# A small vision tower on Trainium2: one inverse for both softmax sets, a table load moved behind PSUM copies, and rows copied ahead of LayerNorm 3's statistics

## The chip, the cores and the metric

One Trainium2 chip; the kernel runs on all 8 of its cores. Each core takes 8 of the 64 images, so nothing is exchanged between cores. The metric is the device time in microseconds of the slowest core.

## The reference

Each image of 4 x 96 x 96 is cut into 9 patches of 32 x 32, so a core holds T = 72 tokens. Cut to what matters:

```python
# tokens: two layernorms around a projection of 4096 values to 192
h = layernorm(layernorm(patches, ln1) @ W_proj + b_proj, ln2)
# differential attention, 12 heads of 16, over the 9 tokens of an image
n = (h - mean(h)) / sqrt(var(h) + eps)
q, k = n @ Wq, n @ Wk            # two maps each
v = n @ Wv
out = softmax(q0 k0 / 4) v - exp(lambda) * (softmax(q1 k1 / 4) v)
h = h + out @ Wo + bo
# feed-forward, weights mixed over three widths and three ratios
n = (h - mean(h)) / sqrt(var(h) + eps)
h = h + gelu(n @ W0.T + b0) @ W1.T + b1
```

## The kernel before, in words

Each engine has its own list of instructions, written out by hand (one function for each of SyncE, GpSimd, ScalarE, VectorE and TensorE); an engine works through its list in order and the lists meet only in semaphores. `x.wait_ge(s, n)` in a list holds everything behind it on that engine until semaphore s has come to n.

**Projection.** x and the 3 MB of W_proj come in pieces over SyncE's queue. TensorE multiplies 32 slices of 128 rows as they land, with extra matmuls on zeros between them (`keep_warm`). VectorE scales x by LayerNorm 1's gain; ScalarE, GpSimd and VectorE make the squares and sums of its statistics. LayerNorm 2 and the statistics of the next one follow on VectorE and ScalarE.

**Attention.** The heads are in two sets t = 0, 1 of six (HJ), with two maps each. The 72 tokens are four groups (TG) of 18 (TU), each on a strip of 32 partitions. TensorE makes keys, queries, scores of both sets (`scores`, L740) and the turned values (L749). VectorE takes the maximum of each set and subtracts it (L564, L569), ScalarE makes the exponential of each set (L414), VectorE sums it (`sums`, L574, 128 x 216 elements to 128 x 12), inverts the sums (`inverse`, L578), multiplies by the sign and exp(lambda) of each map (`signed`, L582) and multiplies the exponentials by that (`weighted`, L588, result pw). Its order is: sums 0, inverse 0, signed 0, sums 1, weighted 0, inverse 1, signed 1, weighted 1. In the same stretch TensorE multiplies values by the output weights (`values`, L766, 16 passes, results in four PSUM banks VW_PS), then turns pw of set 0 and of set 1, adding the two maps on the way (`turn_weights`, L774 and L776). Each float32 matmul shows as two passes. ScalarE, behind the second exponential, asks for the Sqrt table (`table`, L355: a load, then a one-element use), copies the four banks to vw (L421), and copies the turned set 1 to pT (L424); VectorE copies the turned set 0 (L607). TensorE then forms the attention output and adds it to h in PSUM, first with set 0, then with set 1 (L789). The result, with a 193rd column for the mean, is h1.

**LayerNorm 3 and feed-forward.** The rows are used without the mean taken out (weights are centred), and the inverse standard deviation is put in behind the first layer. So h1 goes two ways. As rows: VectorE copies its two halves to hn2 (L613, L614); TensorE, behind a bias matmul (L795) and one keep-warm matmul (L643), turns them (`turn`, L704), and VectorE and ScalarE copy the two results to hT2 (L618, L427). As a scale: VectorE makes statistics (L612) and aggregates them (L616); ScalarE takes the root (`deviation`, L360); VectorE inverts it (L620) and puts it on a diagonal (L623, rdiag2); TensorE spreads it over all partitions (L825, RROW2); VectorE copies it to rrow2 (L627) and multiplies each of six slices of the first layer's result by it (L630, pre). ScalarE applies gelu (L432), behind its own table load. TensorE's list is: the turns, h1 into the output's bank (L801), the mean (L802), the first layer (L808) for slice 0 and half of slice 1, the scale (L825), the rest of the first layer and the second layer (L817). VectorE takes the mean off (L634) and SyncE writes the result.

The mean's matmul writes to the bank that held h1. GpSimd masks W1 behind pw of set 1 (L348).

Of the kernel before, what the change touches and what calls it, by code (L numbers as in the profile page):

```python
# [14 lines left out]

# [1 line left out]

# [11 lines left out]
P = 128  # L31
# [49 lines left out]
def build_program():  # L81
# [19 lines left out]
    def sb(name, shape, dt=F32):  # L101
        return ctx.enter_context(nc.sbuf_tensor(name, shape, dt))

    def sem(name):
        return ctx.enter_context(nc.semaphore(name))

    with ctx:
# [71 lines left out]
        hT2 = sb("hT2", [KH, 2, P])  # L179
        gT = sb("gT", [P, MT, T])  # L180
        res = sb("res", [T, HID])
        warm = sb("warm", [1, 2])

        ps = ctx.enter_context(nc.psum_tensor("ps", [P, 8, 512], F32))
        Y = ps[:, 0, :]
# [14 lines left out]
        def tokens(v):  # L200
# [29 lines left out]
        wo_mean, wo_ok, bo_mean, bo_ok, hn_mean = (sem("wo_mean"), sem("wo_ok"), sem("bo_mean"), sem("bo_ok"),  # L230
                                                   sem("hn_mean"))
        pT_ps, pT_ok, h1_ps, mean_ps = sem("pT_ps"), [sem("pT_ok0"), sem("pT_ok1")], sem("h1_ps"), sem("mean_ps")

        w0_ok, w1_ok, b0_ok, bias_ok = sem("w0_ok"), sem("w1_ok"), sem("b0_ok"), sem("bias_ok")
        hn2_ok, h2T_ps, h2T_ok = sem("hn2_ok"), sem("h2T_ps"), [sem("h2T_ok0"), sem("h2T_ok1")]
# [8 lines left out]
        @block.sync  # L244
        def _(sp):

            def patches(c):
                sp.dma_start(xall[c][:, :], x_d[XAT[c]:XAT[c + 1]].rearrange("(p f) -> p f", p=P)).then_inc(x_in[c], 16)  # L248

            def weights(*pieces):  # L250
                for w in pieces:
                    k0, k1 = WP[w]
                    sp.dma_start(wp[:, k0 * HID:k1 * HID], w_d[k0 * P * HID:k1 * P * HID]  # L253
                                 .rearrange("(p f) -> p f", p=P)).then_inc(w_in[w], 16)

            patches(0)
            weights(0, 1, 2)
            patches(1)
            weights(3, 4)
            patches(2)  # L260
            weights(5, 6)
            patches(3)
            weights(7, 8, 9)
            sp.wait_ge(w_in[5], 16)
            sp.dma_start(wqkv[:, :, :], wqkv_d).then_inc(wqkv_in, 16)
            sp.dma_start(w0[:, :, :], w0_d).then_inc(w0_in, 16)
            sp.dma_start(wo[:, :, :], wo_d).then_inc(wo_in, 16)
            sp.dma_start(w1[:, :, :], w1_d).then_inc(w1_in, 16)
            sp.wait_ge(res_ok, 1)
            sp.dma_start(out_d, res[:, :]).then_inc(out_done, 16)  # L270
            sp.wait_ge(out_done, 16)
# [78 lines left out]

        @block.scalar
        def _(act):
            def table(func):

                act.activation(warm[0:1, 1:2], warm[0:1, 0:1], func).then_inc(act_step, 1)  # L355

            def deviation(i, r, bias):

                act.wait_ge(var_ok, i + 1)
                act.activation(sm[0:r, 8 * i + 4:8 * i + 5], sm[0:r, 8 * i + 3:8 * i + 4], ACT.Sqrt,  # L360
                               bias=bias).then_inc(std_ok, 1)
# [53 lines left out]

            for t in range(2):
                weights(t)
            table(ACT.Sqrt)
            for i in range(TG):
                act.wait_ge(vw_ps, i + 1)  # L420
                act.activation(vw[:, 2 * i:2 * i + 2, :].rearrange("p u d -> p (u d)"), VW_PS[i][0:JK, :],  # L421
                               ACT.Copy).then_inc(vw_ok, 1)
            act.wait_ge(pT_ps, 2)
            act.activation(pT[:, 1, :], PT_PS[1][0:JK, :], ACT.Copy).then_inc(pT_ok[1], 1)  # L424
            deviation(2, P, eps[:, :])
            act.wait_ge(h2T_ps, 2)
            act.activation(hT2[:, 1, :], HT_PS[1], ACT.Copy).then_inc(h2T_ok[1], 1)  # L427
            table(ACT.Gelu_apprx_tanh)
            act.wait_ge(b0_ok, 1)
            for m in range(MT):  # L430
# [5 lines left out]
        def _(dve):  # L436
# [136 lines left out]
                dve.wait_ge(ex_ok, t + 1)  # L573
                return mark(dve.tensor_reduce(rs[:, t], ex[:, t], AX_X, ALU.add))  # L574

            def inverse(t, after):
                dve.wait_ge(dve_step, after)
                return mark(dve.reciprocal(rs[:, t], rs[:, t]))  # L578

            def signed(t, after):  # L580
                dve.wait_ge(dve_step, after)
                return mark(dve.tensor_tensor(rs[:, t], rs[:, t], map_sign[:, t], ALU.mult))  # L582

            def weighted(t, after):

                dve.wait_ge(dve_step, after)
# [7 lines left out]
            max1 = maximum(1)  # L594
            turned_values(1)
            less_maximum(1, max1)
            sum0 = sums(0)
            inv0 = inverse(0, sum0)
            dve.wait_ge(sign_ok, 1)
            sign0 = signed(0, inv0)  # L600
            sum1 = sums(1)
            weighted(0, sign0)
            inv1 = inverse(1, sum1)
            sign1 = signed(1, inv1)
            weighted(1, sign1)
            dve.wait_ge(pT_ps, 1)
            dve.tensor_copy(pT[:, 0, :], PT_PS[0][0:JK, :]).then_inc(pT_ok[0], 1)  # L607


            dve.wait_ge(h1_ps, 1)  # L610

            stats = mark(dve.bn_stats(sm[:, 36:42], H1_PS[:, 0:HID]))  # L612
            dve.tensor_copy(hn2[:, 0:KH], H1_PS[:, 0:KH]).then_inc(hn2_ok, 1)  # L613
            dve.tensor_copy(hn2[:, KH:HM], H1_PS[:, KH:HM]).then_inc(hn2_ok, 1)  # L614
            dve.wait_ge(dve_step, stats)
            dve.bn_aggr(sm[:, 18:20], sm[:, 36:42]).then_inc(var_ok, 1)  # L616
            dve.wait_ge(h2T_ps, 1)
            dve.tensor_copy(hT2[:, 0, :], HT_PS[0]).then_inc(h2T_ok[0], 1)  # L618
            dve.wait_ge(std_ok, 3)
            recip = mark(dve.reciprocal(sm[:, 21:22], sm[:, 20:21]))  # L620
            dve.wait_ge(dve_step, recip)
# [15 lines left out]
        def _(pe):  # L637
# [161 lines left out]

            middle = sel_back[:, :, :].rearrange("p u i -> p (u i)")  # L800
            pe.matmul(FO_PS[0:T, 0:HID], middle, hn2[:, 0:HID], start=False, stop=False)  # L801
            pe.matmul(MEAN_PS, middle, hn2[:, HID:HM], start=True, stop=True).then_inc(mean_ps, 1)  # L802

            def first_layer(m, k):
# [108 lines left out]
```

## Time and profile before

| what | us |
|---|---|
| runs of the kernel | 50.64 and 53.42, median 52.03 |
| the profiled execution | 50.68 |
| its span on the slowest core (6) | 49.1 |
| spans of the eight cores | 47.5 to 49.1 |
| busy in the span: TensorE / VectorE / ScalarE / GpSimd | 40.5 / 23.7 / 17.9 / 21.3 |
| granted clock of TensorE, all cores | 0.995 to 1.000 |

The span runs from the first to the last instruction of a core; the execution's own time is 1.58 us longer. Times of rows count from the span's start on core 6. The order of events is the same on the other cores, shifted by when their share of x has landed. A timeline row gives start and duration of an instruction (or of a run of like ones, with its count); a matmul's end is modelled, and matmuls overlap.

### The profile page before, as it was taken

How to read it: one execution, taken by the hardware profiler on the slowest of the kernel's cores; microseconds unless marked ns; L12 is line 12 of the kernel's file. 1: busy time of each engine (PE TensorE's matmuls, PEld its weight loads, DVE VectorE, ACT ScalarE, POOL GpSimd, SP SyncE). 2: the span in 40 equal slices, each digit the busy share in tenths (PEclk: the TensorE clock that was granted, in tenths of full speed). 3: DMA queues.
4: the chain of work that ended last, by engine and by line, in shares of the span. 5: the costliest groups of instructions: out<-in, count | busy, mean ns of one | idle time of the engine just before them, and what ended most of it. 6: DMA issues, size and time to landing. Idle time of an engine off the chain costs nothing.

```text
span 49.1 us, 1033 instructions; the slowest of 8 cores (47.5 to 49.1 us)
## 1 busy us (share of the span) xinstructions
PE 40.5 (82%) x278; PEld 28.4 (58%) x278; DVE 23.7 (48%) x76; ACT 17.9 (36%) x44; POOL 21.3 (43%) x47
## 2 busy tenths in 40 slices
PE   0499978931999999299779999999999999999900
PEld 0233335810939857095544449997988537999600
DVE  0823900008306916922666875785987236363030
ACT  0069200005005006200452039990399806968000
POOL 2203973008716825877660008995460990000000
PEclk9999999999999999999999999999999999999999
DMA  0388979999999988999998100000000000000001
GB/s 0 50 273 256 104 213 281 285 295 312 323 284 297 278 246 271 275 248 245 228 260 284 37 0 0 0 0 0 13 7 0 0 0 0 0 0 0 0 0 45
DMA packets 2597, 6.64 MB, mean 135 GB/s; under 512 B 306, under 2 KB 992, under 8 KB 2592
## 3 DMA queue, kind: packets, MB, share of 16 engines
q1 hardware_dynamic: 2580, 6.58, 48.1%
q8 instruction: 2, 0.03, 0.3%
q14 instruction: 3, 0.02, 0.2%
q10 hardware_dynamic: 12, 0.01, 0.0%
HBM read 6.53 MB, written 0.06 MB: 134 GB/s over the span
## 4 chain that ended last, share of the span: by engine, by line
PE 48%; DMA 24%; SPq 11%; DVE 5%; issue 5%; ACT 1%; DVEq 0%; ACTq 0%
DMA xall<-x 24%; SPq L253 8%; PE ps L643 6%; PE ps L808 6%; PE ps L720 6%; PE ps L766 5%; PE ps L817 4%; PE ps L661 3%; SPq L248 3%; PE ps L740 2%; PE ps L789 2%; DVE xsum L467 2%; PE ps L704 2%; PE ps L749 2%; PE ps L666 2%
## 5 line engine op out<-in xcount | busy, mean ns | idle before, releaser
L661 PE MATMUL ps<-wp,xg 128*98 128x192 f32 x64 | 12.5, 337 | 0.8 <-DMA wp<-w_patch 0.6
L643 PE MATMUL ps<-zeros 128*128 128x512 bf16 x28 | 9.8, 460 | 3.6 <-DVE zeros L445 1.9
L661 PEld LDWEIGHTS ps<-wp,xg 128*98 128x98 f32 x64 | 10.0, 168 | 3.8 <-issue 3.7
L457 DVE TENSOR_TENSOR xg<-xall 128x576 f32<-128x576 f32 x4 | 3.0, 759 | 10.7 <-DMA xall<-x 10.7
L292 POOL TENSOR_TENSOR xadd<-xall 128x288 f32<-128x288 f32 x4 | 4.9, 1225 | 5.9 <-DMA xall<-x 5.9
L643 PEld LDWEIGHTS ps<-zeros 128*128 128x128 bf16 x28 | 2.9, 110 | 7.9 <-issue 7.1
L368 ACT ACTIVATE xsq<-xall 128x576 f32<-128x576 f32 x4 | 2.9, 733 | 12.3 <-DMA xall<-x 12.2
L355 ACT ACT_TABLE_LOAD x4 | 5.1, 1283 | 3.0 <-DVE warm L451 2.9
L333 POOL TENSOR_TENSOR w<-w,co_e 96x384 f32<-96x384 f32 (+3 forms) x6 | 3.5, 612 | 4.1 <-DVE rdiag L522 4.1
L808 PE MATMUL ps<-hT,w 96*128 96x128 f32 x24 | 3.1, 280 | 0.0
L348 POOL TENSOR_TENSOR w<-w,co_e 128x288 f32<-128x288 f32 (+1 forms) x3 | 2.4, 828 | 1.6 <-DVE pw L588 1.6
L469 DVE TENSOR_REDUCE xsum<-xsq 128x72 f32<-128x576 f32 x4 | 3.0, 746 | 0.1
L720 PE MATMUL ps<-hT,wqkv_sb 96*128 96x128 f32 x24 | 2.9, 277 | 0.0
L766 PE MATMUL ps<-wo_c,vz 96*108 96x193 f32 x16 | 2.9, 331 | 0.0
L808 PEld LDWEIGHTS ps<-hT,w 96*128 96x128 f32 x24 | 2.8, 192 | 0.0
L720 PEld LDWEIGHTS ps<-hT,wqkv_sb 96*128 96x128 f32 x24 | 2.8, 192 | 0.0
L339 POOL TENSOR_TENSOR vz<-vT,xall 96x216 f32<-96x216 f32 x4 | 2.1, 552 | 1.2 <-DVE vT L548 1.2
L766 PEld LDWEIGHTS ps<-wo_c,vz 96*108 96x108 f32 x16 | 2.5, 173 | 0.1
L292 POOL TENSOR_TENSOR xadd<-xadd 128x144 f32<-128x144 f32 x4 | 2.0, 488 | 0.6
L817 PE MATMUL ps<-w,gT 128*72 128x192 f32 x12 | 2.1, 326 | 0.0
L432 ACT ACTIVATE gT<-pre,b_c 128x72 f32<-128x72 f32 x6 | 1.8, 349 | 0.6 <-DVE pre L630 0.4
L297 POOL COPY xg<-xall 128x64 f32<-128x64 f32 x1 | 0.8, 827 | 2.8 <-DMA xall<-x 2.8
(124 smaller groups left out, 54.7 us busy)
## 6 DMA issues: line engine op xcount, KB each, us to landing
wp<-w_patch SPq DMA_DIRECT2D x6, 384.0 KB, 10.8
wp<-w_patch SPq DMA_DIRECT2D x4, 192.0 KB, 8.9
wqkv_sb<-wqkv SPq DMA_DIRECT2D x1, 720.0 KB, 8.4
xall<-x SPq DMA_DIRECT2D x2, 288.0 KB, 11.2
w<-w_fc SPq DMA_DIRECT2D x1, 576.0 KB, 9.9
w<-w_out SPq DMA_DIRECT2D x1, 576.0 KB, 10.6
xall<-x SPq DMA_DIRECT2D x1, 386.0 KB, 8.1
xall<-x SPq DMA_DIRECT2D x1, 320.0 KB, 3.3
```

The costliest lines, as they stand in the source:

```text
L253: sp.dma_start(wp[:, k0 * HID:k1 * HID], w_d[k0 * P * HID:k1 * P * HID] .rearrange("(p f) -> p f", p=P)).then_inc(w_in[w], 16)
L292: step(pool.tensor_tensor(half, have[:, 0:k], have[:, k:2 * k], ALU.add))
L333: pool.tensor_tensor(v, v, co_w0[0:KH, :, s:s + 1].to_broadcast([KH, 2, b - a]), ALU.mult).then_inc(w0_ok, 1)
L355: act.activation(warm[0:1, 1:2], warm[0:1, 0:1], func).then_inc(act_step, 1)
L457: dve.tensor_tensor(xg[:, k0:k1, 0:T], xr[c], gain[:, k0:k1].unsqueeze(2).to_broadcast([P, XK, T]), ALU.mult).then_inc(xg_ok, 1)
L469: dve.tensor_reduce(xsum[:, c, 1, :], xsq[:, c].rearrange("p a t b -> p t a b"), AX_XY, ALU.add).then_inc(sum_sq_ok, 1)
L643: pe.matmul(WARM_PS, zeros[:, 0:P], zeros[:, :], start=True, stop=True)
L661: last = pe.matmul(Y[0:ROWS, 0:HID], xg[:, k, :], wp[:, k * HID:(k + 1) * HID], start=(k == 0), stop=(k == NK - 1), skip_group_check=True)
L720: last = pe.matmul(dst, wqkv[:, k, c0 + g * P:c0 + (g + 1) * P], hT[:, k, :], start=(k == 0), stop=(k == 1))
L766: last = pe.matmul(VW_PS[i][0:JK, j * HM:(j + 1) * HM], vz[:, 2 * i + j].rearrange("d j k -> d (j k)"), wo_c[:, 2 * i // TG, :], start=Tru ...
L808: last = pe.matmul(FC_PS[m % len(FC_PS)], w0[:, k, m * P:(m + 1) * P], hT2[:, k, :], start=(k == 0), stop=(k == 1))
L817: return pe.matmul(FO_PS[0:T, 0:HID], gT[:, m, :], w1[:, m, :], start=False, stop=(m == MT - 1))
```

## The change

There are three parts. First, VectorE makes the sums of both softmax sets, then one reciprocal and one sign product over both (128 x 24), then the two weighted products. Second, ScalarE copies vw and pT of set 1 first and asks for the Sqrt table behind that; its copy of the second half of hT2 comes ahead of the standard deviation instead of behind it. Third, VectorE copies h1's rows to hn2 ahead of the statistics, and the aggregation of the statistics goes behind the copy of hT2's first half; a new semaphore, h1_used, says that the statistics have read h1, and TensorE waits for it ahead of the mean's matmul, which writes to the same bank. The one-element uses of the tables get a column each.

```diff
@@ ScalarE
             def table(func):
 
-                act.activation(warm[0:1, 1:2], warm[0:1, 0:1], func).then_inc(act_step, 1)
+                at = next(tables)
+                act.activation(warm[0:1, at:at + 1], warm[0:1, 0:1], func).then_inc(act_step, 1)
...
             for t in range(2):
                 weights(t)
-            table(ACT.Sqrt)
             for i in range(TG):
                 act.wait_ge(vw_ps, i + 1)
                 act.activation(vw[:, 2 * i:2 * i + 2, :].rearrange("p u d -> p (u d)"), VW_PS[i][0:JK, :],
                                ACT.Copy).then_inc(vw_ok, 1)
             act.wait_ge(pT_ps, 2)
             act.activation(pT[:, 1, :], PT_PS[1][0:JK, :], ACT.Copy).then_inc(pT_ok[1], 1)
-            deviation(2, P, eps[:, :])
+            table(ACT.Sqrt)
             act.wait_ge(h2T_ps, 2)
             act.activation(hT2[:, 1, :], HT_PS[1], ACT.Copy).then_inc(h2T_ok[1], 1)
+            deviation(2, P, eps[:, :])
             table(ACT.Gelu_apprx_tanh)
@@ VectorE
-            sum0 = sums(0)
-            inv0 = inverse(0, sum0)
+            sums(0)
+            sum1 = sums(1)
+            dve.wait_ge(dve_step, sum1)
+            inverse = mark(dve.reciprocal(rs[:, :], rs[:, :]))
             dve.wait_ge(sign_ok, 1)
-            sign0 = signed(0, inv0)
-            sum1 = sums(1)
-            weighted(0, sign0)
-            inv1 = inverse(1, sum1)
-            sign1 = signed(1, inv1)
-            weighted(1, sign1)
+            dve.wait_ge(dve_step, inverse)
+            signed = mark(dve.tensor_tensor(rs[:, :], rs[:, :], map_sign[:, :], ALU.mult))
+            weighted(0, signed)
+            weighted(1, signed)
...
             dve.wait_ge(h1_ps, 1)
 
-            stats = mark(dve.bn_stats(sm[:, 36:42], H1_PS[:, 0:HID]))
             dve.tensor_copy(hn2[:, 0:KH], H1_PS[:, 0:KH]).then_inc(hn2_ok, 1)
             dve.tensor_copy(hn2[:, KH:HM], H1_PS[:, KH:HM]).then_inc(hn2_ok, 1)
-            dve.wait_ge(dve_step, stats)
-            dve.bn_aggr(sm[:, 18:20], sm[:, 36:42]).then_inc(var_ok, 1)
+            dve.bn_stats(sm[:, 36:42], H1_PS[:, 0:HID]).then_inc(h1_used, 1)
             dve.wait_ge(h2T_ps, 1)
             dve.tensor_copy(hT2[:, 0, :], HT_PS[0]).then_inc(h2T_ok[0], 1)
+            dve.wait_ge(h1_used, 1)
+            dve.bn_aggr(sm[:, 18:20], sm[:, 36:42]).then_inc(var_ok, 1)
             dve.wait_ge(std_ok, 3)
@@ TensorE
             pe.matmul(FO_PS[0:T, 0:HID], middle, hn2[:, 0:HID], start=False, stop=False)
+            pe.wait_ge(h1_used, 1)
             pe.matmul(MEAN_PS, middle, hn2[:, HID:HM], start=True, stop=True).then_inc(mean_ps, 1)
```

## Rows read from the trace of the kernel before

**Rows 1.** Page, part 4: the chain that ended last, by engine

```profile
PE 48%; DMA 24%; SPq 11%; DVE 5%; issue 5%; ACT 1%; DVEq 0%; ACTq 0%
```

**Rows 2.** Timeline, VectorE, softmax: start us, us, engine, line, operation, out<-in

```profile
35.46 0.36 DVE L574 TENSOR_REDUCE rs<-ex 128x12 f32<-128x216 f32 x1
35.93 0.23 DVE L578 RECIPROCAL rs<-rs 128x12 f32<-128x12 f32 x1
36.26 0.22 DVE L582 TENSOR_TENSOR rs<-rs,map_sign 128x12 f32<-128x12 f32 x1
36.41 0.36 DVE L574 TENSOR_REDUCE rs<-ex 128x12 f32<-128x216 f32 x1
36.69 0.37 DVE L588 TENSOR_TENSOR pw<-ex,rs 128x216 f32<-128x216 f32 x1
...
37.58 0.38 DVE L588 TENSOR_TENSOR pw<-ex,rs 128x216 f32<-128x216 f32 x1
```

**Rows 3.** Timeline, ScalarE, softmax to h1

```profile
36.04 1.28 ACT L355 ACT_TABLE_LOAD   x1
...
37.44 1.58 ACT L421 ACTIVATE vw<-ps 108x386 f32<-108x386 f32 x4
38.93 0.25 ACT L424 ACTIVATE pT<-ps 108x128 f32<-108x128 f32 x1
```

**Rows 4.** Chain that ended last, in order of time

```profile
37.84 0.22 PE ps L776 x2
```

**Rows 5.** Timeline, TensorE and its weight loads (PEld), softmax to h1

```profile
38.08 0.26 PEld L774 LDWEIGHTS ps<-ident,pw 128*108 128x108 f32 x2 [0.22 <-issue]
...
38.38 0.38 PE L776 MATMUL ps<-ident,pw 128*108 128x128 f32 x2
...
39.43 0.52 PE L789 MATMUL ps<-vw,pT 108*18 108x193 f32 x8 [0.20 <-ACT pT L424]
```

**Rows 6.** Timeline, VectorE, LayerNorm 3

```profile
40.08 0.37 DVE L612 BATCH_NORM_STATS2 sm<-ps 128x6 f32<-128x192 f32 x1 [1.62 <-PE ps L789]
40.36 0.24 DVE L613 COPY hn<-ps 128x96 f32<-128x96 f32 x1
...
40.68 0.17 DVE L616 BATCH_NORM_AGGREGATE sm<-sm 128x2 f32<-128x6 f32 x1
41.14 0.28 DVE L618 COPY hT<-ps 96x128 f32<-96x128 f32 x1 [0.28 <-PE ps L704]
41.34 0.16 DVE L620 RECIPROCAL sm<-sm 128x1 f32<-128x1 f32 x1
41.68 0.26 DVE L623 TENSOR_SCALAR rdiag<-sel_back,sm 128x72 f32<-128x72 f32 x1 [0.18 <-DVE sm L620]
```

**Rows 7.** Timeline, ScalarE, LayerNorm 3 and first gelu

```profile
40.95 0.29 ACT L360 ACTIVATE sm<-sm,eps 128x1 f32<-128x1 f32 x1 [1.77 <-DVE sm L616]
41.29 0.27 ACT L427 ACTIVATE hT<-ps 96x128 f32<-96x128 f32 x1
...
43.49 2.01 ACT L432 ACTIVATE gT<-pre,b_c 128x72 f32<-128x72 f32 x6 [0.41 <-DVE pre L630]
```

**Rows 8.** Timeline, TensorE and its weight loads (PEld), LayerNorm 3

```profile
40.35 0.39 PE L643 MATMUL ps<-zeros 128*128 128x512 bf16 x1
...
40.71 0.29 PEld L704 LDWEIGHTS ps<-ident,hn 128*96 128x96 f32 x2 [0.27 <-issue]
...
41.54 0.74 PEld L808 LDWEIGHTS ps<-hT,w 96*128 96x128 f32 x6
...
42.31 0.34 PE L825 MATMUL ps<-rdiag,ones 128*128 128x72 f32 x2
```

**Rows 9.** Windows: us, busy of PE, PEld, DVE, ACT, POOL (instructions), clock, DMA share, GB/s

```profile
19.40:20.70 1.30, 0.40 (x3) 0.11 (x2) 1.30 (x3) 0.58 (x2) 1.16 (x2) 1.00 1.16 325
42.30:46.70 4.40, 4.36 (x34) 3.82 (x32) 1.48 (x7) 2.59 (x8) 0.00 (x0) 1.00 0.00 0
```

More of the change, by code:

```diff
@@ L18 @@
+import itertools
 from contextlib import ExitStack
@@ L181, in build_program @@
         res = sb("res", [T, HID])
-        warm = sb("warm", [1, 2])
+        warm = sb("warm", [1, 5])
         ps = ctx.enter_context(nc.psum_tensor("ps", [P, 8, 512], F32))
@@ L232, in build_program @@
         pT_ps, pT_ok, h1_ps, mean_ps = sem("pT_ps"), [sem("pT_ok0"), sem("pT_ok1")], sem("h1_ps"), sem("mean_ps")
+        h1_used = sem("h1_used")
         w0_ok, w1_ok, b0_ok, bias_ok = sem("w0_ok"), sem("w1_ok"), sem("b0_ok"), sem("bias_ok")
@@ L352, in _ @@
         def _(act):
+            tables = itertools.count(1)
             def table(func):
-                act.activation(warm[0:1, 1:2], warm[0:1, 0:1], func).then_inc(act_step, 1)
+                at = next(tables)
+                act.activation(warm[0:1, at:at + 1], warm[0:1, 0:1], func).then_inc(act_step, 1)
             def deviation(i, r, bias):
@@ L574, in sums @@
                 return mark(dve.tensor_reduce(rs[:, t], ex[:, t], AX_X, ALU.add))
[L576 to L582, printed above, removed]
             def weighted(t, after):
```

## The prediction

> **What bounds the kernel now.** I read the chain that ended last first. Almost half of the span is TensorE and a quarter the load of x [rows 1]; with the load over, the rest of the chain is TensorE's instruction order with three short looks at other engines. The change touches two stretches of it: from the softmax to the attention output h1 (35.2 to 39.9 us on core 6, the slowest) and from h1 to the row scale of LayerNorm 3 (39.9 to 42.3). Behind that, from 42.3 to 46.7, the windows show TensorE busy for 4.36 of 4.40 us [rows 9]: whatever moves the scale's matmul moves the end by the same amount, since nothing behind it has slack to give up. So the question is only when RROW2's matmul (L825, at 42.31) [rows 8] starts. I then took the timelines of VectorE, ScalarE and TensorE there, one instruction at a time, and read which start stands about 0.1 behind which end.
>
> Hand-overs, from those rows: an end to the next dependent start on VectorE 0.11 (sum ends 35.82, reciprocal 35.93) [rows 2]; VectorE's end to TensorE's weight load 0.12 (pw of set 1 ends 37.96, load 38.08) [rows 2, 5]; VectorE's to ScalarE 0.10 (40.85 to 40.95) and ScalarE's to VectorE 0.10 (41.24 to 41.34) [rows 6, 7]. Two VectorE instructions that wait for nothing follow each other at 0.28 where the first has 216 elements (36.41 to 36.69) [rows 2].
>
> **Part 1, the inverses.** Removed: one reciprocal (0.23) and one sign product (0.22), with a hand-over each. Before, pw of set 0 ended at 37.06 and that of set 1 at 37.96 [rows 2]. After: the sums of set 1 need the second exponential, done when the table load starts at 36.04 [rows 3], so they start near 36.12 instead of 36.41 and end at 36.48. Reciprocal 36.59 to 36.82, sign 36.93 to 37.15, pw 0 37.26 to 37.63, pw 1 (0.28 later, 0.38 long) 37.54 to 37.92. I take 24 elements at the price of 12; the difference in length between 216 and 12 elements, 0.36 against 0.23, makes 12 more worth under 0.01. So set 1 comes 0.04 earlier, and set 0 comes 0.57 later. TensorE turned set 0 without any wait before, its result complete at 38.06, then waited for set 1 and completed it at 38.76, 0.80 behind the end of pw 1 [rows 4, 5]. After, it first waits for set 0: complete at 37.63 + 0.80 = 38.43. Set 1 is four more passes at 0.11 (two passes of L776 took 0.22 in the chain, 37.84 to 38.06 [rows 4], so four take 0.44): complete at 38.87, 0.11 later than before. The saved instructions were off the path and the delayed ones are now on it.
>
> **Part 2, ScalarE empties PSUM first.** The table load (1.28 from 36.04) ended at 37.32 and the four copies to vw ran from 37.44, at 0.37 each, until pT of set 1 started at 38.93 [rows 3]. The transposed set 1 was there at 38.76, so by a hand-over of 0.10 ScalarE was late by only 0.07. With the load moved behind, the copies follow the values' matmuls and are done by about 38.0; pT 1 starts at 38.87 + 0.10 = 38.97 and the second group of h1 (L789, 0.50 behind that start: 38.93 to 39.43 [rows 3, 5]) at 39.47. **h1: 0.04 late.** The bounds: -0.33 if TensorE isn't held up by pw 0 (turned at 38.50, copied at 38.60), +0.37 if the whole delay of set 0 (38.43 against 38.06) reaches h1. I take +0.04, worked from rows at every step. W1's masking on GpSimd starts behind pw 1 as before, so it doesn't move.
>
> The Sqrt load now starts behind pT 1, at about 39.24, and with its first use ScalarE is free at 39.24 + 1.28 + 0.12 = 40.64. It is wanted at 41.16, so 0.5 us cover it. The Gelu load comes behind the standard deviation now (about 41.75 instead of 41.6), is over with its first use near 43.15, and the first gelu, at 43.49 before [rows 7], is wanted at 43.76 by the sum below. Both cost nothing; if a load grew by d, the excess over 0.5 would be the price.
>
> **Part 3, rows copied ahead of the statistics.** Before, the statistics (issue to issue 0.28: 40.08 to 40.36) stood ahead of the copies [rows 6], and TensorE's weight load for the first turn started at 40.71, 0.11 behind the first copy's end at 40.60 [rows 6, 8]. After, the first copy starts at 40.12. The keep-warm matmul ahead of the turn starts at 40.39; 512 columns at full clock (2.4 GHz) are 0.21 us, so the turn can start at 40.60 to 40.61 instead of 40.74: here TensorE, not the copy, sets the start. Bounds: 40.51 (the copy alone) and 40.78 (the modelled end of the keep-warm matmul, with h1's shift). hT2's first copy stands 0.40 behind the turn (40.74 to 41.14): now 41.01 to 41.29. The first layer begins 0.12 behind its end (41.42 to 41.54 before [rows 6, 8]), so at 41.41: 0.13 early, and it would reach L825 at 42.18.
>
> But the aggregation has gone behind that copy. It follows at 0.17 (two copies took the 0.32 from 40.36 to 40.68 [rows 6]; an instruction behind hT2's copy would be as close): 41.17 to 41.34, against 40.68 to 40.85. Standard deviation 41.44 to 41.73 (ScalarE's hT2 copy, 0.55 behind the turn, starts at 41.16 and is ahead of it). Reciprocal 41.83 to 41.99. The diagonal, 0.18 behind it and 0.26 long [rows 6]: 42.17 to 42.43. Weight load 0.12 behind, matmul 0.03 behind that: **42.58**. Before, the diagonal ended at 41.94, and L825 was not waiting for it [rows 6, 8]. Now it is late by 0.40 against 42.18, and by 0.27 against 42.31. What was slack in the order of before is spent. The new wait of TensorE for the statistics, ahead of the mean's matmul, costs nothing: statistics start near 40.44 and end by 40.81, the matmul behind them comes past 41. The mean's copy on VectorE stays behind the diagonal and nobody waits for it.
>
> **Sum.** -0.13 from the earlier turn (h1's +0.04 in it), +0.40 wait for the scale: +0.27. The profiled execution took 50.68 us, 49.1 of span and 1.58 around it, which nothing here touches. 50.68 + 0.27 = **50.95 us**. It agrees with the faster of the two runs shown (50.64); the median of 52.03 is only the middle between that and 53.42, 5% apart with no change in code.
>
> One rule of the Trainium skill speaks against part 2. Row first: the load takes 1.28 us, and the next instruction starts 0.01 to 0.02 behind its end (the first use of the table lies between 37.32 and 37.44 [rows 3]). "ScalarE: Activation LUTs", What ACT_TABLE_LOAD costs, gives about 1283 ns for it and about 1380 ns of drain besides. If the drain were paid at the new place, ScalarE would be free at 42.02, L825 would start near 43.36, and the time be 51.7. The row decides for me, since it shows no second part of that size.
>
> **Rivals.** (B) h1 comes early after all: pw 0 doesn't hold TensorE and all the ScalarE delay goes, h1 0.33 early instead of 0.04 late, 50.95 - 0.37 = 50.6. For it: ScalarE did hold pT 1. Against: the 0.12 from pw 1 to the weight load. (C) The turn doesn't start earlier, since TensorE's queue needs the keep-warm matmul drained: everything behind is 0.17 later, 51.1. For it: 40.35 + 0.39 is 40.74, exactly the turn's start. Against: the load at 40.71 stands just where the copy's hand-over puts it. (D) The other side: a moved table load costs twice its row (2.56) at the new place. It decides from 1.8 us on; ScalarE would be free at 41.92, 0.76 later than wanted, L825 near 43.3, and the time 51.7 or somewhat over, slower by 2%. (E) TensorE now stands still for about 0.40 before L825; if the granted clock fell from its upper level (2.4 GHz) to the lower (1.2) there, the 4.36 busy us behind could double: 55. Against: from 19.4 to 20.7 TensorE was busy for 0.40 of 1.30 us and the clock granted stayed 1.00 [rows 9]. (F) Over 1 us is gained somewhere; all favourable bounds together make 0.5 below the run of before, so I see no mechanism.
>
> **How the numbers follow.** The sum 0.58, B 0.18, C 0.12, D 0.03, E 0.05, F 0.04. A measurement of this kernel tells about 2% from no change (1.0 us): the sum, B and C lie within it. Faster 0.04, same 0.88, slower 0.08. The likeliest case's own range is 50.7 to 51.3. For 8 in 10 the low end is 50.2 (h1 0.33 early, -0.37, and the scale in time, -0.40, from 50.95), the high end 52.1: all bounds unfavourable make 51.5, D 51.7, and a median as uneven as the one shown (52.03) lies in it.
>
> **What would show it.** In the profile after: pw 0 about 0.6 later and pw 1 hardly earlier, counted from the exponentials; a wait of TensorE before turning set 0; pT 1 on ScalarE right behind TensorE and not behind vw; the turn 0.13 to 0.2 closer to h1; L825 waiting for the diagonal (VectorE L623 as its releaser) by about 0.4; TensorE without a break behind it. Wrong if L825 stands closer to h1 than 2.36 us (39.95 to 42.31), or if the time is under 50.4 or over 51.5.

## The result, and the profile after

Over 42 runs of the changed kernel and 41 of the one before, the median went from 51.24 to 51.49 us; the ratio is 1.0113, with an interval of 1.0083 to 1.0143. The medians are over all runs, while the ratio leaves out those in a slower state that runs of either kernel fall into, so the two need not agree. By the ratio the change makes the kernel 1.1% slower (0.57 us of 51, by the interval 0.4 to 0.7), less than the 2% that I had set as the bound of "no change". I had forecast +0.27 us: the direction came out, the size is about twice that.

The rows are of core 1 of the profiled execution (span 49.4 us, clock granted 1.00), the slowest of those with an undisturbed clock: core 3, at 50.8, had a clock of 0.966. The span says little about so small a change, since x lands at other moments on each core and in each execution (on the eight cores of the kernel before, the second softmax exponential starts anywhere from 34.02 to 35.64). So I compare one stretch: from the start of the second softmax exponential on ScalarE to the start of the last VectorE instruction, res. In the timelines of the kernel before, core 6, these are

```profile
35.64 0.38 ACT L414 ACTIVATE ex<-ex 128x216 f32<-128x216 f32 x1 [0.42 <-DVE ex L569]
...
46.84 0.41 DVE L634 TENSOR_SCALAR res<-ps,sm 72x192 f32<-72x192 f32 x1 [1.79 <-PE ps L817]
```

and of the changed kernel, core 1, the exponential is in a fence below and res is

```profile
47.10 0.41 DVE L631 TENSOR_SCALAR res<-ps,sm 72x192 f32<-72x192 f32 x1 [1.79 <-PE ps L815]
```

Before, the stretch is 46.84 - 35.64 = 11.20 us, after 47.10 - 35.45 = 11.65, and on the eight cores of either execution it differs by 0.02 at most. **The change costs 0.45 us in this stretch.** The experiments below put 0.33 of it down to the third part, where TensorE comes to wait for the scale, and 0.13 to the first, where it comes to wait for set 0; the second part gives back 0.03. All times "from the exponential" below are counted so.

VectorE in the softmax, timeline (start us, duration us, engine, line, operation, out<-in):

```profile
35.93 0.38 DVE L579 TENSOR_REDUCE rs<-ex 128x12 f32<-128x216 f32 x1 [0.29 <-ACT ex L419]
36.41 0.30 DVE L597 RECIPROCAL rs<-rs 128x24 f32<-128x24 f32 x1
36.82 0.18 DVE L600 TENSOR_TENSOR rs<-rs,map_sign 128x24 f32<-128x24 f32 x1
37.11 0.68 DVE L585 TENSOR_TENSOR pw<-ex,rs 128x216 f32<-128x216 f32 x2
```

It answers to [rows 2]. The sums of set 1 start at 35.93, 0.48 from the exponential instead of 0.77: as forecast, 0.3 earlier. The one reciprocal takes 0.30, where I had taken the 0.23 of 12 elements. The weighted products start at 1.66 from the exponential; pw 0 had started at 1.05 before. The second of them, seen alone, is

```profile
37.41 0.38 DVE L585 TENSOR_TENSOR pw<-ex,rs 128x216 f32<-128x216 f32 x1
```

so pw 1 starts at 1.96 from the exponential, where it had started at 1.94. The joint inverse makes set 0 0.6 later, and set 1 no earlier.

ScalarE from the exponential to h1:

```profile
35.45 0.38 ACT L419 ACTIVATE ex<-ex 128x216 f32<-128x216 f32 x1 [0.42 <-DVE ex L574]
...
38.83 0.28 ACT L428 ACTIVATE pT<-ps 108x128 f32<-108x128 f32 x1 [0.81 <-PE ps L773]
39.13 1.28 ACT L360 ACT_TABLE_LOAD   x1
40.42 0.20 ACT L360 ACTIVATE warm<-warm 1x1 f32<-1x1 f32 x1
```

Against [rows 3], no table load stands ahead of the vw copies, and yet pT of set 1 starts at 3.38 from the exponential; before it was 3.29. The load takes 1.28 again and its first use begins 0.01 behind its end; with that first use ScalarE is done at 40.62, 0.37 us before its next copy starts. "ScalarE: Activation LUTs" of the Trainium skill, What ACT_TABLE_LOAD costs, puts 1380 ns of drain beside the load; no row here shows it, so the trace decides.

TensorE from turning the weights to the second layer:

```profile
37.64 0.44 PE L771 MATMUL ps<-ident,pw 128*108 128x128 f32 x2 [0.21 <-DVE pw L585]
...
38.95 0.94 PE L786 MATMUL ps<-vw,pT 108*18 108x193 f32 x16 [0.21 <-DVE pT L604]
...
40.51 0.38 PE L701 MATMUL ps<-ident,hn 128*96 128x128 f32 x2
...
41.33 0.91 PE L806 MATMUL ps<-hT,w 96*128 96x128 f32 x6
42.50 0.41 PE L823 MATMUL ps<-rdiag,ones 128*128 128x72 f32 x2 [0.27 <-DVE rdiag L620]
42.75 2.22 PE L806 MATMUL ps<-hT,w 96*128 96x128 f32 x18
44.81 2.12 PE L815 MATMUL ps<-w,gT 128*72 128x192 f32 x12
```

Against [rows 5, 8]: L771 (L774 before) waits for set 0 where it waited for nothing; the second group of h1 ends at 39.89, 4.44 from the exponential, instead of 4.31; the turn (L701) starts 0.62 behind that end instead of 0.79; and the scale's matmul (L823, L825 before) starts at 7.05 from the exponential instead of 6.67.

VectorE, then ScalarE, in LayerNorm 3:

```profile
40.01 0.26 DVE L609 COPY hn<-ps 128x96 f32<-128x96 f32 x1 [1.31 <-PE ps L786]
40.18 0.25 DVE L610 COPY hn<-ps 128x97 f32<-128x97 f32 x1
40.35 0.35 DVE L611 BATCH_NORM_STATS2 sm<-ps 128x6 f32<-128x192 f32 x1
40.89 0.29 DVE L613 COPY hT<-ps 96x128 f32<-96x128 f32 x1 [0.19 <-PE ps L701]
41.10 0.17 DVE L615 BATCH_NORM_AGGREGATE sm<-sm 128x2 f32<-128x6 f32 x1
41.76 0.16 DVE L617 RECIPROCAL sm<-sm 128x1 f32<-128x1 f32 x1 [0.49 <-ACT sm L365]
42.10 0.26 DVE L620 TENSOR_SCALAR rdiag<-sel_back,sm 128x72 f32<-128x72 f32 x1 [0.18 <-DVE sm L617]
```

```profile
40.99 0.27 ACT L431 ACTIVATE hT<-ps 96x128 f32<-96x128 f32 x1 [0.37 <-PE ps L701]
41.36 0.29 ACT L365 ACTIVATE sm<-sm,eps 128x1 f32<-128x1 f32 x1
```

Against [rows 6, 7]: both row copies are ahead of the statistics, hT2's first copy comes 0.06 earlier from the exponential, and the aggregation 0.61 later (5.65 instead of 5.04). Root, reciprocal and diagonal keep their distances. The diagonal ends at 42.36, and L823's row starts 0.14 behind.

The chain that ended last, in order of time, shows both new waits:

```profile
37.11 0.40 DVE pw L585
...
42.10 0.27 DVE rdiag L620
...
42.50 0.41 PE ps L823 x2
```

The chain runs through VectorE's pw to L771, and through the diagonal to L823. In the chain of before it was TensorE itself at both places: the values (L766) stood ahead of the first turn, and six passes of the first layer (41.59 to 42.48) ahead of L825. And the windows of the stretch up to L823 and behind it (busy time of PE, PEld, DVE, ACT, POOL with counts; clock; DMA share; GB/s):

```profile
37.40:42.50 5.10, 4.37 (x40) 3.05 (x40) 2.23 (x11) 3.65 (x7) 2.40 (x3) 1.00 0.00 0
42.50:47.00 4.50, 4.42 (x32) 3.88 (x32) 1.48 (x7) 2.48 (x8) 0.00 (x0) 1.00 0.00 0
```

TensorE is nearly as full behind the scale as it was [rows 9], and the granted clock stayed at 1.00, its upper level, across the wait of 0.4: rival E is out. Core 3's clock was low only between 20 and 28 us, ahead of the stretch, and its stretch too is 11.65.

### The profile page after: what moved, and what is told of

It reads as the page before. It is cut to its first block, busy times and chain, and to the rows that moved or that the text cites. A ratio compares the mean times of both kernels' runs of the same rounds, so it can differ in the third digit from the quotient of the medians.

```text
span 50.8 us, 1030 instructions; the slowest of 8 cores (48.6 to 50.8 us)
## 1 busy us (share of the span) xinstructions
PE 40.8 (80%) x278; PEld 29.3 (58%) x278; DVE 23.8 (47%) x74; ACT 18.3 (36%) x44; POOL 21.3 (42%) x47
## 2 busy tenths in 40 slices
DMA packets 2597, 6.64 MB, mean 131 GB/s; under 512 B 306, under 2 KB 992, under 8 KB 2592
## 3 DMA queue, kind: packets, MB, share of 16 engines
HBM read 6.53 MB, written 0.06 MB: 130 GB/s over the span
## 4 chain that ended last, share of the span: by engine, by line
PE 42%; DMA 24%; SPq 10%; DVE 10%; issue 7%; ACT 1%; DVEq 1%; ACTq 0%
DMA xall<-x 24%; PE ps L658 8%; SPq L255 7%; PE ps L640 6%; PE ps L717 5%; PE ps L806 4%; PE ps L815 4%; SPq L250 3%; PE ps L663 2%; PE ps L786 2%; DVE xsum L472 2%; DVE mx L569 1%; PE ps L771 1%; PE ps L701 1%; PE ps L737 1%
## 5 line engine op out<-in xcount | busy, mean ns | idle before, releaser
L658 PE MATMUL ps<-wp,xg 128*98 128x192 f32 x64 | 13.5, 357 | 1.8 <-POOL xg L299 1.2
L658 PEld LDWEIGHTS ps<-wp,xg 128*98 128x98 f32 x64 | 11.0, 180 | 4.3 <-issue 3.7
L640 PE MATMUL ps<-zeros 128*128 128x512 bf16 x28 | 9.2, 437 | 2.7 <-DVE zeros L450 1.9
L806 PE MATMUL ps<-hT,w 96*128 96x128 f32 x24 | 3.1, 280 | 0.0
L806 PEld LDWEIGHTS ps<-hT,w 96*128 96x128 f32 x24 | 2.8, 192 | 0.1
L663 PE MATMUL ps<-xsum,meanw 128*2 128x144 f32 x4 | 1.0, 352 | 1.8 <-DVE xsum L472 1.8
L815 PE MATMUL ps<-w,gT 128*72 128x192 f32 x12 | 2.1, 326 | 0.0
```

Source lines behind the costliest of these rows:

```text
L640: pe.matmul(WARM_PS, zeros[:, 0:P], zeros[:, :], start=True, stop=True)
L658: last = pe.matmul(Y[0:ROWS, 0:HID], xg[:, k, :], wp[:, k * HID:(k + 1) * HID], start=(k == 0), stop=(k == NK - 1), skip_group_check=True)
L806: last = pe.matmul(FC_PS[m % len(FC_PS)], w0[:, k, m * P:(m + 1) * P], hT2[:, k, :], start=(k == 0), stop=(k == 1))
L815: return pe.matmul(FO_PS[0:T, 0:HID], gT[:, m, :], w1[:, m, :], start=False, stop=(m == MT - 1))
```

## The experiments

The stretch from the exponential to res is the measure that tells parts apart. The runs' times carry the load of x, which spreads the slowest core by more than any part is worth; the intervals of the experiments, from 4 to 13 runs each, reach 0.4 to 1.1% to each side.

| kernel | h1 ends | scale's matmul | res | ratio to before (interval) |
|---|---|---|---|---|
| before | 4.31 | 6.67 | 11.20 | |
| changed | 4.44 | 7.05 | 11.65 | 1.0113 (1.0083 to 1.0143) |
| e1 inverses alone | 4.43 | 6.80 | 11.33 | 0.9979 (0.9912 to 1.0046) |
| e2 table alone | 4.27 | 6.64 | 11.17 | 1.0033 (0.9988 to 1.0079) |
| e3 rows alone | 4.31 | 6.93 | 11.53 | 0.9961 (0.9896 to 1.0026) |
| e4 changed, scale later | 4.44 | 7.06 | 11.20 | 0.9950 (0.9900 to 1.0000) |
| e5 changed, aggregation ahead | 4.43 | 6.78 | 11.37 | 1.0101 (1.0030 to 1.0171) |
| e6 as e4, old inverses | 4.28 | 6.91 | 11.06 | 0.9944 (0.9887 to 1.0000) |
| e7 changed, scale last | 4.44 | 8.18 | 12.23 | 1.0221 (1.0108 to 1.0335) |
| e8 as e6, interleaved | 4.02 | 6.64 | 10.78 | 0.9896 (0.9811 to 0.9980) |
| e10 as e8, aggregation ahead | 4.01 | 6.78 | 10.86 | 0.9950 (0.9892 to 1.0008) |
| e12 before, interleaved, table moved | 4.01 | 6.37 | 10.90 | 0.9939 (0.9890 to 0.9988) |

Times in us from the start of the second exponential, read in the timelines; cores of one execution agree to within 0.02.

**The parts one by one.** Each is the kernel before with a part of the diff shown ahead of the prediction; in short:

```diff
 e1, VectorE
-            (sums, inverse, signed, weighted of set 0, then of set 1, interleaved as before)
+            sums(0), sums(1), one reciprocal, one product, weighted(0), weighted(1)
 e2, ScalarE
-            table(ACT.Sqrt)
             (vw and pT copies)
+            table(ACT.Sqrt)
 e3, ScalarE
-            deviation(2, P, eps[:, :])
             (hT2's second copy)
+            deviation(2, P, eps[:, :])
 e3, VectorE
-            bn_stats, two copies to hn2, bn_aggr, hT2's first copy
+            two copies to hn2, bn_stats, hT2's first copy, bn_aggr
 e3, TensorE
+            pe.wait_ge(h1_used, 1)
```

> Only the first part of the change. I count from the start of the second softmax exponential to the start of the last VectorE instruction (res): 11.20 us in the kernel before, 11.65 in the changed one. Theory: the one inverse delays set 0's weights, TensorE waits for them, and h1 ends 0.13 late (4.44 instead of 4.31 from that exponential), all of which reaches the end: 11.33, ratio about 1.0025. Rival: ScalarE's place in the queue and not the inverse makes h1 late; then TensorE waits for set 0 here too, but pT of set 1 starts behind the vw copies as before (3.29) and the end stays at 11.20, ratio 1.000.

> Only the Sqrt table moved behind the PSUM copies; standard deviation ahead of hT2's copy as before. Theory: pT of set 1 starts 0.07 earlier (3.22 instead of 3.29 from the second exponential) and the load is hidden: 11.13 from exponential to res, ratio 0.999. Rival (a load costs twice its row there, or a drain stands behind it): the standard deviation starts late, by 0.5 us or more, and the end comes after 11.20, ratio 1.005 or more.

> The third part alone: rows copied ahead of the statistics, aggregation behind hT2's first copy, standard deviation behind ScalarE's copy; inverses and table as before. Theory: h1 ends at 4.31 as before, the turn starts 0.16 earlier, the scale's matmul waits for the diagonal and starts 0.25 later, and its weights are not loaded ahead (0.07 more): 11.20 + 0.32 = 11.52, ratio about 1.006. Rival: the rows gain and the loss is all in the softmax part: 11.05 to 11.20, ratio 0.997 to 1.000.

The stretch: 11.33, 11.17, 11.53, that is +0.13, -0.03, +0.33, together +0.43 of the 0.45. So the parts hardly touch each other. e1 and e3 come within 0.01 of their theory, and in e2 the load is hidden as expected (it gained 0.03 and not 0.07: pT's copy starts 0.06 earlier, but takes 0.28 instead of 0.25 with ScalarE idle ahead of it, and 0.03 arrives). The device times don't resolve it: the three ratios multiply to 0.997, against 1.011 for the whole change, and e3's interval even ends below the 1.006 that its stretch would make. So the size of the parts rests on the stretch alone, and that the 1.1% comes from the same places is argued from it, not shown by device times.

**Is the wait for the scale the loss of the third part?** e4 is the changed kernel with

```diff
+            first_layer(1, 1)
+            first_layer(2, 0)
             pe.wait_ge(rdiag2_ok, 1)
             pe.matmul(RROW2_PS, ...)
-            first_layer(1, 1)
+            first_layer(2, 1)
```

> The changed kernel with the scale's matmul (RROW2) moved behind two more half slices of the first layer, so that the diagonal is ready when TensorE comes to it. Theory (the wait for the scale is the loss of the third part): the matmul starts near 7.1 as before but with 4 more passes done ahead of it, and the end comes 0.4 earlier: 11.65 - 0.40 = 11.25, ratio about 1.001 against the kernel before. Rival: the row scale bounds the products on VectorE and the gelu chain behind it, TensorE waits there instead, and the end stays near 11.6, ratio 1.008 or more.

It came to 11.20. TensorE in e4, core 1:

```profile
42.43 0.40 PE L826 MATMUL ps<-rdiag,ones 128*128 128x72 f32 x2
42.67 1.10 PE L806 MATMUL ps<-hT,w 96*128 96x128 f32 x8
```

The matmul still starts as soon as the diagonal allows (7.06), but half slices stand in the place of the wait. With the wait filled, the earlier turn (0.17) pays for the delayed h1 (0.13). The 0.04 between them does not arrive, because TensorE comes to the scale just as the diagonal is ready and its weights are again not loaded ahead: L826 to the next L806 takes 0.24 (42.43 to 42.67), and 0.18 in the kernel before. e7 puts the matmul behind slice 4:

```diff
+            first_layer(1, 1)
+            for m in range(2, ahead):
+                first_layer(m, 0)
+                first_layer(m, 1)
             pe.wait_ge(rdiag2_ok, 1)
             pe.matmul(RROW2_PS, ...)
-            first_layer(1, 1)
-            for m in range(2, MT):
+            for m in range(ahead, MT):
```

> The changed kernel with the scale's matmul behind slice 4 of the first layer, the last place before a PSUM bank is used again. Theory: moving it later is free only until VectorE's product of slice 0 must free a bank for slice 5. The scale then starts near 8.2, the first product ends near 9.35, and TensorE stands still for about 1.1 before slice 5: 12.2 to 12.3 from exponential to res, ratio about 1.02. Rival: the products and gelus catch up behind it and the end is within 0.1 of the version with the scale behind half of slice 2 (11.20).

TensorE in e7, core 2:

```profile
43.22 0.34 PE L828 MATMUL ps<-rdiag,ones 128*128 128x72 f32 x2
44.45 0.69 PE L806 MATMUL ps<-hT,w 96*128 96x128 f32 x4 [0.89 <-DVE pre L627]
```

12.23: TensorE now stands still until VectorE's first product frees a bank (the last idle time named in the row). Free room for the scale's matmul ends between these two places.

**The other way round:** e5 leaves TensorE's order and puts the aggregation back ahead of hT2's copy on VectorE, and the root ahead of ScalarE's copy.

```diff
 VectorE
+            dve.wait_ge(h1_used, 1)
+            dve.bn_aggr(sm[:, 18:20], sm[:, 36:42]).then_inc(var_ok, 1)
             (hT2's first copy)
-            dve.wait_ge(h1_used, 1)
-            dve.bn_aggr(sm[:, 18:20], sm[:, 36:42]).then_inc(var_ok, 1)
 ScalarE
+            deviation(2, P, eps[:, :])
             (hT2's second copy)
-            deviation(2, P, eps[:, :])
```

> The changed kernel with the aggregation put back ahead of hT2's first copy (behind the statistics) and the standard deviation back ahead of ScalarE's copy. Theory: the aggregation starts near 5.36 from the second exponential instead of 5.65, hT2's first copy moves from 5.44 to 5.53, the diagonal is ready near 6.62, and the scale's matmul starts at about 6.76 instead of 7.05: exponential to res 11.29 (11.65 in the changed kernel, 11.20 before), ratio about 1.002 against before. Rival: the copy of the turned rows, now behind the aggregation, loses as much as the scale gains: 11.5 or more.

11.37, not 11.29: scale's matmul at 6.78, 0.02 behind what I worked out, but 4.59 from there to res instead of the 4.53 of before. I had left out that a matmul that waits for its semaphore has not loaded its weights ahead, though e3's expectation had it. The same price is in the changed kernel: L823 to the next L806 takes 0.25 (42.50 to 42.75) there, and in the kernel before, where L825 starts at 42.31 [rows 8], it takes 0.18:

```profile
42.49 2.22 PE L808 MATMUL ps<-hT,w 96*128 96x128 f32 x18
```

The expectation also has only one of two waits. ScalarE copies hT2's second half behind the root, at 40.45 on core 0, and TensorE, which starts the first layer at 40.50, comes to the scale only at 41.39: 0.89 later, where it had taken 0.74 before (41.57 to 42.31). Both waits end at about the same place here; e10 below shows the second by itself.

**Do the parts add up, and what is set 0 worth?** e6 is e4 with the inverses one by one as before; e8 is e6 with another order on VectorE:

```diff
             sum0 = sums(0)
             inv0 = inverse(0, sum0)
+            sum1 = sums(1)
             dve.wait_ge(sign_ok, 1)
             sign0 = signed(0, inv0)
-            sum1 = sums(1)
-            weighted(0, sign0)
             inv1 = inverse(1, sum1)
+            weighted(0, sign0)
             sign1 = signed(1, inv1)
             weighted(1, sign1)
```

> Table moved, rows ahead of the statistics, scale's matmul two half slices later, and the two sets' inverses one by one as before. Theory: the parts add up. The third part's turn gain (0.17) and the table's 0.03 are kept, and neither the delayed set 0 nor the wait for the scale is there: 11.20 - 0.17 = 11.03 from exponential to res, ratio 0.997 against before. Rival: with h1 earlier, the diagonal is still what TensorE waits for, and the end stays at 11.15 to 11.20.

> As the version with the old inverses, table moved, rows ahead and scale later, but with VectorE's softmax instructions interleaved: sums 0, inverse 0, sums 1, signed 0, inverse 1, weighted 0, signed 1, weighted 1. Theory: pw 0 is ready as early as before (about 1.46 from the second exponential), pw 1 near 1.96 instead of 2.32, TensorE turns set 1 right behind set 0, pT of set 1 starts at 2.96 instead of 3.23, h1 ends near 4.00: 11.03 - 0.27 = 10.76 from exponential to res, ratio about 0.991 against before. Rival: the first group of h1 or the fourth vw copy bounds h1 then, and less than 0.1 is gained.

11.06 and 10.78. VectorE in e8, core 0 (its second exponential starts at 35.03):

```profile
35.33 0.23 DVE L583 RECIPROCAL rs<-rs 128x12 f32<-128x12 f32 x1
35.52 0.38 DVE L579 TENSOR_REDUCE rs<-ex 128x12 f32<-128x216 f32 x1
35.81 0.16 DVE L587 TENSOR_TENSOR rs<-rs,map_sign 128x12 f32<-128x12 f32 x1
36.00 0.23 DVE L583 RECIPROCAL rs<-rs 128x12 f32<-128x12 f32 x1
36.14 0.34 DVE L593 TENSOR_TENSOR pw<-ex,rs 128x216 f32<-128x216 f32 x1
36.40 0.17 DVE L587 TENSOR_TENSOR rs<-rs,map_sign 128x12 f32<-128x12 f32 x1
36.67 0.38 DVE L593 TENSOR_TENSOR pw<-ex,rs 128x216 f32<-128x216 f32 x1
```

Between most instructions and the one that needs their result now stands another, which fills the hand-over: sums 1 starts while the first reciprocal runs. pw 0 starts at 1.11 (before 1.05) and pw 1 at 1.64 (before 1.94, changed kernel 1.96). TensorE turns both sets without a wait, and h1 ends 0.42 earlier than in the changed kernel. **In the stretch e8 beats both kernels**, before by 0.42 us and changed by 0.87; its new order alone is worth 0.28 (e6 against e8). Its device time is 0.9896 of before (0.9811 to 0.9980), from six runs only, and was not measured against the changed kernel. It keeps the moved table and the early rows, and drops the joint inverse. e12 is e2 with the diff of e8, so it has only the new order and the moved table:

> The kernel before with the interleaved order in the softmax and the table moved, and nothing of the third part (statistics ahead of the rows, scale in its old place). Theory: h1 ends near 4.01 instead of 4.31 from the second exponential, and nothing behind it changes: 10.91 from exponential to res (11.20 before, 10.78 with rows ahead and the scale later), ratio 0.994. Rival: with h1 earlier the Sqrt load or W1's masks on GpSimd bound the end, and it comes after 11.0.

10.90: 0.30 of the 0.42 come from these two, and 0.12 from rows ahead with the scale later. e10 is e8 with the diff of e5, and tries for the rest:

> The interleaved version with the aggregation back ahead of hT2's first copy and the standard deviation ahead of ScalarE's copy. Theory: in the interleaved version TensorE still waits a little for the diagonal (matmul at 6.64, 0.42 behind the diagonal's start, and 0.07 without its weights loaded ahead); with the diagonal 0.3 earlier that goes, and hT2's copy loses 0.02: 10.73 from exponential to res (10.78 in the interleaved version, 11.20 before), ratio about 0.991. Rival: hT2's copies lose more than 0.05 behind the aggregation and the root, and the end is at 10.8 or later.

It came to 10.86, so the rival holds. Timeline of e10, core 0:

```profile
41.70 0.29 DVE L623 COPY hT<-ps 96x128 f32<-96x128 f32 x1
...
41.87 0.29 ACT L365 ACTIVATE sm<-sm,eps 128x1 f32<-128x1 f32 x1 [0.46 <-DVE sm L621]
42.07 0.26 ACT L432 ACTIVATE hT<-ps 96x128 f32<-96x128 f32 x1
42.10 1.31 PEld L814 LDWEIGHTS ps<-hT,w 96*128 96x128 f32 x10
...
43.44 0.34 PE L834 MATMUL ps<-rdiag,ones 128*128 128x72 f32 x2
```

The aggregation is early, so the root is ready first on ScalarE and hT2's second half is copied behind it, from 42.07 to 42.33. The first layer's second matmul waits for that: L834 starts 1.31 behind the first L814, in e8 1.19 (40.48 to 41.67). So with the scale's matmul later, the change's order (copies first, aggregation and root behind them) is the better one: 10.78 in e8 against 10.86. With that matmul in its old place it is the worse one: 11.65 against the 11.37 of e5. The swaps on VectorE and on ScalarE were always run together, so what either is worth alone stays open.

**The mis-sized reciprocal.** e9 adds to the kernel before, in VectorE's wait for h1, two reciprocals and a product:

```diff
+            dve.reciprocal(ro[:, 0, 0:48], rq[:, 0:48])
+            dve.reciprocal(ro[:, 1, 0:96], rq[:, 0:96])
+            dve.tensor_tensor(ro[:, 2, 0:96], rq[:, 0:96], rq[:, 0:96], ALU.mult)
```

> The kernel before with three extra VectorE instructions on a tile of ones, in the 1.6 us in which VectorE waits for h1: reciprocals of 128x48 and 128x96 and a product of 128x96; their results are not used. Theory: a reciprocal costs about 0.006 us per element of a row (0.16 for 1, 0.23 for 12, 0.30 for 24), so 0.44 for 48 and 0.72 for 96, and the product of 96 about 0.26; that is why the one inverse over 24 elements was 0.07 longer than I took it. Rival: it costs per element what the sum does (0.36 for 216), so about 0.25 and 0.29, and the 0.30 of the 24 elements has another cause (its place behind a wait). The end stays at 11.20 from the second exponential either way, if all three fit in the gap.

VectorE in e9, core 4:

```profile
39.16 0.44 DVE L612 RECIPROCAL ro<-rq 128x48 f32<-128x48 f32 x1
39.52 0.69 DVE L613 RECIPROCAL ro<-rq 128x96 f32<-128x96 f32 x1
40.13 0.65 DVE L614 TENSOR_TENSOR ro<-rq 128x96 f32<-128x96 f32 x1
```

0.16 for one element of a row [rows 6], 0.23 for 12, 0.30 for 24 (the changed kernel), 0.44 for 48 and 0.69 for 96: 5 to 6 ns for each element. (The last two ran beside GpSimd, of which more below; from 12 to 24, without it, the slope is the same 6 ns.) Products of 24, 96 and 216 elements take 0.18, 0.25 (e11 below) and 0.38 (the changed kernel), about 1 ns for each. My figure for 12 more elements was no slope of either: it took the length of a sum over 216 and that of a reciprocal of 12. The two reciprocals of 12 take 0.23 and 0.21 in the kernel before, and one of 24 takes 0.30, so joining them saves the fixed part of one, 0.14, and nothing for the elements. "VectorE: DVE Perf Modes" of the Trainium skill (First, the fixed hardware budget) says that the reciprocal is an iterated divide with a repeat count of 8; a slope several times that of a product fits an iterated divide, and no run here counts the repeats.

The product of 96 took 0.65 instead of the 0.26 expected. e11 repeats it, with a copy from SBUF to SBUF, at the same place and behind the last product of the first layer:

```diff
+            dve.tensor_tensor(ro[:, 0, 0:96], rq[:, 0:96], rq[:, 0:96], ALU.mult)
+            dve.tensor_copy(ro[:, 1, 0:96], rq[:, 0:96])
             dve.wait_ge(h1_ps, 1)
...
+            dve.tensor_tensor(ro[:, 2, 0:96], rq[:, 0:96], rq[:, 0:96], ALU.mult)
+            dve.tensor_copy(ro[:, 3, 0:96], rq[:, 0:96])
             dve.wait_ge(fo_ok, 1)
```

> The kernel before with four extra VectorE instructions on a tile of ones whose results are not used: a product of two 128x96 SBUF tiles and a copy of one, once behind pT's copy, where GpSimd masks W1, and once behind the last product of the first layer, where GpSimd does nothing. In the run with the reciprocals such a product took 0.65 us beside GpSimd. Theory: two SBUF inputs on VectorE share something with GpSimd, so the product beside it takes about 0.6 and the one without it 0.25, and the copies 0.2 in both places. Rival: the 0.65 came from its place behind the long reciprocal, and both products take about 0.25.

VectorE in e11, core 2:

```profile
38.33 1.00 DVE L612 TENSOR_TENSOR ro<-rq 128x96 f32<-128x96 f32 x1
39.25 0.67 DVE L613 COPY ro<-rq 128x96 f32<-128x96 f32 x1
...
44.92 0.25 DVE L637 TENSOR_TENSOR ro<-rq 128x96 f32<-128x96 f32 x1
45.09 0.20 DVE L638 COPY ro<-rq 128x96 f32<-128x96 f32 x1
```

with GpSimd masking W1 on the same core (the first two of its three instructions):

```profile
38.06 1.15 POOL L350 TENSOR_TENSOR w<-w,co_e 128x576 f32<-128x576 f32 x1 [1.65 <-DVE pw L591]
39.17 0.68 POOL L350 TENSOR_TENSOR w<-w,co_e 128x288 f32<-128x288 f32 x1
```

Product 1.00 beside GpSimd and 0.25 without it, copy 0.67 and 0.20. The theory holds for the product, and is too narrow: the copy has one input and is slowed too. Their lengths go with GpSimd's instructions: the product ends at 39.33, 0.11 behind the end of GpSimd's first instruction, and the copy at 39.92, 0.07 behind the end of its second. On all eight cores of e11 it is the same. In e9 the product starts beside GpSimd's second instruction, the shorter one, and also ends 0.11 behind it (40.78 and 40.67 on core 4), so it takes 0.65.

Not every instruction is held so. In the kernel before, GpSimd makes vz while VectorE sums set 0:

```profile
35.40 1.06 POOL L339 TENSOR_TENSOR vz<-vT,xall 96x216 f32<-96x216 f32 x2 [0.62 <-DVE vT L548]
```

and that sum (35.46) takes 0.36 like the sum of set 1 (36.41) [rows 2]. The reciprocal of 48 in e9 is over while GpSimd's first instruction still runs. The stretch is 11.20 and 11.21 in e9 and e11, as before.

## Why the prediction was right and where it was wrong

- **What bounds it**: right. Only the start of the scale's matmul and TensorE's unbroken work behind it count (2.31 from L823 to L815 after, 2.23 before, from L825 to L817), and e4 shows it by taking the wait away.
- **Inverses**: mechanism right, size wrong. I had 36.59 to 36.82 for the reciprocal, 0.23 long; it is 0.30, since I priced 12 more elements at under 0.01 and not by the reciprocal's own slope (0.16 for 1, 0.23 for 12 stand in rows I quoted). The sign product went the other way: 0.18, where I used 0.22; the 0.22 of before overlaps GpSimd's vz and the other sign product there takes 0.17. In all pw 0 came 0.04 later than worked out, and pT 1 0.05 (3.38 against 3.33). pw 1, which I had 0.04 earlier than before, came 0.02 later.
- **h1 0.04 late**: it is 0.13. Beside the 0.05, pT's copy takes 0.28 on an idle ScalarE, where I used the 0.25 of a busy one; 0.01 is left over. The second group of h1 starts 0.25 behind the end of that copy in both kernels. The ScalarE part is worth 0.03 (e2), not the 0.07 that it was late.
- **Table loads hidden**: right for both (the Sqrt load and its first use are done at 40.62, wanted at 40.99; those of the Gelu table at 43.17, and the first gelu starts at 43.75, behind its product).
- **The turn**: 0.17 closer to h1, as worked out; rival C is out.
- **The scale**: the order of events and the releaser are as forecast. Aggregation 0.21 behind hT2's copy instead of 0.16, so the diagonal starts at 6.65 from the exponential, where my sum has 42.17 - 35.64 = 6.53.
- **Behind the wait**: I moved the end by as much as L825. It moves by 0.07 more, for the weights that are not loaded ahead of a matmul that waits. e5 shows the same.
- **Sum**: 0.27 forecast, 0.45 in the stretch. The 0.18 between them: 0.09 from h1, 0.02 from the scale's later start behind it (7.05 - 4.44 = 2.61 against 2.59), 0.07 behind it. The runs say 0.57, with 0.45 inside their interval. **The step that failed is the size of these terms, h1's first: 0.13 late and not 0.04, because the joint reciprocal and pT's copy were priced too low; then the weight load behind a wait, which the sum had at nothing.** 0.02 to 0.05 more stands in the trace between LayerNorm 1's last product (mustd) and the exponential: 11.26 to 11.29 after (seven cores; core 3, with its clock low there, has 11.58) and 11.24 before. Its cause stays open: e2, which shares the moved table, has 11.24, e1 and e3 have 11.26 to 11.28, and e4, whose code ahead of it is the changed kernel's, 11.25. What else makes 0.57 of 0.45 no run shows.
- **The base**: 50.68 lies low among the 41 runs of before; 11 of them are lower, and their median is 51.24. So 51.49 lies in the range of 50.2 to 52.1, but over the 50.7 to 51.3 that I gave the likeliest case.
- **Rivals**: B's mechanism, a TensorE not held by set 0, is what e8 builds, at the -0.3 that I had as the bound of h1. D and F are out.

## What to carry to other kernels

Before joining two small instructions of two data sets, ask who uses the first set alone: the join makes it wait for the second, and saves nothing if the saved instruction wasn't on the path or has a cost per element. Filling the hand-over of one set with an instruction of the other (e8) gets the gain that the join was after. When something is moved ahead, look at what goes behind it and where its consumer stands in the other engine's list: here a matmul two half slices later turned the third part's loss of 0.33 in the stretch into a gain of 0.11 (e6 against e2).

## What the runs showed of the hardware that I had not expected

- A float32 reciprocal on VectorE costs 5 to 6 ns for each element of a row (0.23 us for 12, 0.69 for 96), where a product costs about 1 ns (0.18 us for 24, 0.38 for 216).
- Some VectorE instructions from SBUF to SBUF are held by GpSimd's float32 products: a 96-element product took 1.00 us in e11 and 0.65 in e9 instead of 0.25, a 96-element copy with a single input 0.67 instead of 0.20, and they end 0.11 and 0.07 us behind the GpSimd instruction that they overlap. A sum over 216 elements was not slowed (0.36 with and without). VectorE's first copy of h1's rows, from PSUM, took 0.24 in e11 with GpSimd still at work, as in the kernel before [rows 6]. The Trainium skill, "VectorE: DVE Perf Modes" (Two Vector instructions with no wait between them), names a second SBUF read interface shared with GpSimd, used by a second SBUF input and by an only input in a 2-port mode; both rows fit that, but no run here looked at which mode the copy was in.
- A matmul that waits for its semaphore costs 0.07 us over its wait (0.25 to the next matmul in the changed kernel), against one whose weights are loaded beside the work ahead of it (0.18 in the kernel before).
